# A three-block decoder on eight cores: retention, query product and P.V in plain float32 instead of split float32, with gates loaded earlier and a new order up to the softmax

## The diff under test

- Retention: q, k, v and the decayed scores are kept as float32 (`qk_f`, `v_f`, `s_f` with four buffers); scores and outputs are one plain matmul each instead of three, and their hi and lo copies are gone.
- Query product: plain float32 from `w_raw`, by token tile; the two `wq` pieces are no longer split, and the transposed rows are copied once (`yt`).
- P.V: plain float32, two heads of a pair alternate and write the two 64-row halves of one bank; `v_c` and `pt` are plain copies (`pt` one copy on ScalarE and two on VectorE per head), and the addition of halves is gone.
- Loads: the four gate pieces are issued ahead of the first FFN pieces; some late FFN pieces are issued earlier.
- Order: the mix, the projection, the last context values and the first softmax rows come in a new order; the memsets of the query buffers move forward, as these have a place of their own.

```diff
-LO_ON_POOL = (3, 5, 9, 11, 13, 15, 17, 19, 21, 23)
+LO_ON_POOL = (3, 5, 9, 11, 13, 15, 17, 19, 23)
+SPLIT = [n for n, p in enumerate(PIECES) if p[0] != "wq"]
...
-            load_piece(SLOTS + 4)
-            load_piece(SLOTS + 5)
+            for n in range(SLOTS + 4, 2 * SLOTS + 2):
+                load_piece(n)
...
-                if u >= 2:
-                    w = u - 2
-                    dve.wait_ge(qk_hi_done, w + 1)
...
-                    dve.tensor_tensor(out_, qk_sin[:, w % 2, :], raw(hi_), ALU.subtract).then_inc(qk_lo_done, 1)
...
             def scores(h):
...
-                    m = mm3(pe, P[:TT, mix_bank("s", h), cols], qk_hi[r, 1, c, key], qk_lo[r, 1, c, key], qk_hi[r, 0, c, s * TT:T], qk_lo[r, 0, c, s * TT:T])
+                    m = pe.matmul(P[:TT, mix_bank("s", h), cols], qk_f[r, 1, c, key], qk_f[r, 0, c, s * TT:T], start=True, stop=True)
...
             def outputs(h):
...
-                    m = mm3(pe, P[:TT, bank, cols], s_hi[:, h % 2, tile], s_lo[:, h % 2, tile], v_hi[:, 0, v], v_lo[:, 0, v], True, t == 0)
...
+                    pe.matmul(P[:TT, bank, cols], s_f[:, h % 4, tile], v_f[:, 0, v], start=True, stop=t == 0)
+                pe.matmul(P[:TT, bank, cols], s_f[:, h % 4, T:T + TT], v_f[:, 1, v], start=False, stop=True).then_inc(pv_done, 1)
...
+            def queries(t, blocks):
+                pe.wait_ge(b_yt, t + 1)
+                for b in blocks:
+                    n, cols = FIRST["wq"] + b // 2, slice((b % 2) * 128, (b % 2 + 1) * 128)
+                    pe.wait_ge(w_in[SLOT[n]], 16 * (ROUND[n] + 1))
                     for c in range(KC):
-                        m = mm3(pe, P[:, 4 + u, j * T:(j + 1) * T], hi[:, c, cols], lo[:, c, cols], yt_hi[:, c, :], yt_lo[:, c, :], c == 0, c == KC - 1)
...
+                        m = pe.matmul(P[:, 4 + t, b * TT:(b + 1) * TT], view(w_raw, n)[:, c, cols], yt[:, c, t * TT:(t + 1) * TT], start=c == 0, stop=c == KC - 1)
...
+            context_values(4)
+            turned_y(0)
+            queries(0, (0, 1))
+            turned_y(1)
+            queries(0, (2, 3))
+            queries(1, range(KC))
...
+            def cross_outputs(c, chunks):
+                if 1 <= c < KC - 1 and 0 in chunks:
+                    pe.wait_ge(o_copied, c)
+                o = slice((c % 2) * T, (c % 2 + 1) * T)
+                for s in chunks:
+                    for h in (2 * c, 2 * c + 1):
+                        rows = slice((h % 2) * DK, (h % 2 + 1) * DK)
                         if s % 2 == 0:
-                            pe.wait_ge(made, 3 * h + g + 1)
...
+                            pe.wait_ge(*pt_copied(h, s // 2))
+                        m = pe.matmul(P[rows, out_bank(c), o], v_c[:, s, h * DK:(h + 1) * DK], pt[:, h % 4, s // 2, (s % 2) * T:(s % 2 + 1) * T],
+                                      start=s == 0, stop=s == NST - 1)
```

More of the change, by code:

```diff
@@ L158, in build @@
                     [("pad_s", [128, 4 * (T + TT)], F32), ("nrm", [TT, 2, H, DV], F32)],
-                    [("s_lo", [TT, 2, T + TT], F32R), ("s_hi", [TT, 2, T + TT], F32R),
+                    [("s_f", [TT, 4, T + TT], F32),
                      ("xt_hi", [128, KC, T], F32R), ("xt_lo", [128, KC, T], F32R), ("pad_nrm", [128, 256], F32),
[L161 to L170, removed]
+                     ("qk_f", [128, 2, KC, T], F32), ("v_f", [TT, 2, 1024], F32), ("dmat", [TT, H, T], F32)],
+                    [("xn2", [TT, NT, D], F32), ("yt", [128, KC, T], F32)],
+                    [("o_f", [128, KC, T], F32), ("prob", [TT, 2, 2, SC], F32), ("pt", [ST, 4, 3, 2 * T], F32)])
+        xn, s_f, xt_hi, xt_lo, qk_f, v_f, dmat, nrm = (
+            ra[n] for n in ("xn", "s_f", "xt_hi", "xt_lo", "qk_f", "v_f", "dmat", "nrm"))
+        xn2, yt, prob, pt, o_f = (ra[n] for n in ("xn2", "yt", "prob", "pt", "o_f"))
         h_g, cn, cr, xq_t, cout = (ra[n] for n in ("h_g", "cn", "cr", "xq_t", "cout"))
@@ L211, in build @@
             "ln_stats", "ln_var", "ln_eps", "ln_rstd", "xn_done", "xt_full", "xt_hi_done", "xt_lo_done"))
[L212 to L217, removed]
+        (c_hi_done, c_lo_done, k_full, k_hi_done, k_lo_done, bv_full, bv_done) = (sem(n) for n in (
+            "c_hi_done", "c_lo_done", "k_full", "k_hi_done", "k_lo_done", "bv_full", "bv_done"))
+        (qk_full, qk_raw_done, qk_shuf, qk_sin_done, qk_cos_done, qk_rot) = (sem(n) for n in (
+            "qk_full", "qk_raw_done", "qk_shuf", "qk_sin_done", "qk_cos_done", "qk_rot"))
+        (v_full, v_done, s_full, s_mul, pv_done) = (sem(n) for n in ("v_full", "v_done", "s_full", "s_mul", "pv_done"))
         (gn_stats, gn_var, gn_eps, gn_rstd, gn_shift, nrm_act, nrm_dve, gate_full, gate_done, t_full) = (sem(n) for n in (
@@ L223, in build @@
             "f_abs", "wf_tot", "wf_scale", "wf_round", "wf_q", "wf_round_pool"))
[L224 to L227, removed]
+        (bo_in, b_stats, b_var, b_eps, b_rstd, b_xn, b_xbias, b_xt_full, b_yt, b_q_full, b_q_hi, b_q_lo) = (sem(n) for n in (
+            "bo_in", "b_stats", "b_var", "b_eps", "b_rstd", "b_xn", "b_xbias", "b_xt_full", "b_yt", "b_q_full", "b_q_hi", "b_q_lo"))
+        (sc_full, max_done, exp_done, pt_full, pt_act, pt_dve, o_full, o_copied) = (sem(n) for n in (
+            "sc_full", "max_done", "exp_done", "pt_full", "pt_act", "pt_dve", "o_full", "o_copied"))
         (r_inv, r_exp, r_full, r_done, on_f, on_hi_done, on_lo_done, z_full, x2_done) = (sem(n) for n in (
@@ L238, in build @@
         b1_split, b1_zero, b1_row_in, rr_zero = (sem(n) for n in ("b1_split", "b1_zero", "b1_row_in", "rr_zero"))
-        y_half, b_zero, w_lo_pool = (sem(n) for n in ("y_half", "b_zero", "w_lo_pool"))
+        y_half, w_lo_pool, q_zero = (sem(n) for n in ("y_half", "w_lo_pool", "q_zero"))
         RING = (6, 7, 4, 5)
@@ L268, in lo_made, with hi_made, unit @@
         def lo_made(n):
-            made = [m for m in range(n + 1) if (m in LO_ON_POOL) == (n in LO_ON_POOL)]
+            made = [m for m in SPLIT if m <= n and (m in LO_ON_POOL) == (n in LO_ON_POOL)]
             return (w_lo_pool if n in LO_ON_POOL else w_lo_dve), len(made)
+        def hi_made(n):
+            return w_hi_done, SPLIT.index(n) + 1
+        def unit(h, t):
+            return UNITS.index((h, t)) + 1
         def mix_bank(kind, i):
+            if (kind, i) == ("b", NST - 1):
+                return VALUES_BANK
             return RING[MIX.index((kind, i)) % 4]
@@ L397, in load_ffn @@
                 sp.dma_start(f_piece(n), w_ffn[n % (2 * NF)]).then_inc(f_in[F_SLOT[n]], 16)
-            for n in range(2 * SLOTS, FIRST["wq"]):
+            for n in range(2 * SLOTS + 2, FIRST["wq"]):
                 load_piece(n)
-            for n in range(NF, NF + 4):
+            for n in range(NF, NF + 2):
                 load_ffn(n)
@@ L404, in _ @@
                 load_piece(n)
-            for n in range(NF + 4, 2 * NF):
+            for n in range(NF + 2, 2 * NF):
                 load_ffn(n)
@@ L410, in _ @@
                 load_piece(n)
-            for i in (3, 4, 5, 6, 7, 11, 12):
+            for i in (3, 4, 5, 6, 7, 11, 12, 13, 14):
                 load_ffn(2 * NF + i)
@@ L422, in _ @@
             sp.dma_start(b2_b[:, :], b2.rearrange("(a n) -> a n", a=1).broadcast_to([TT, D])).then_inc(f_bias, 16)
-            for i in (8, 9, 13, 14, 10, 15):
+            for i in (8, 9, 10, 15):
                 load_ffn(2 * NF + i)
@@ L476, in _ @@
                     w_split_lo(9)
-            for n in (11, 13, 15, 17):
+            w_split_lo(11)
+            pool.wait_ge(qk_rot, 4)
+            for q in (q_hi, q_lo):
+                pool.memset(raw(q[:, :, :, :]), 0.0).then_inc(q_zero, 1)
+            for n in (13, 15, 17):
                 w_split_lo(n)
@@ L651, in q_split @@
+            def q_split(t):
+                act.wait_ge(b_q_full, t + 1)
+                act.wait_ge(q_zero, 2)
                 for j in range(2):
                     rows = slice(j * DK, (j + 1) * DK)
-                    act.activation(q_hi[rows, 2 * u:2 * u + 2, j, :], P[rows, 4 + u, 0:2 * T].rearrange("p (c t) -> p c t", c=2), ACT.Copy, scale=QK_SCALE).then_inc(b_q_hi, 1)
+                    act.activation(q_hi[rows, :, j, t * TT:(t + 1) * TT], P[rows, 4 + t, 0:KC * TT].rearrange("p (c t) -> p c t", c=KC), ACT.Copy, scale=QK_SCALE).then_inc(b_q_hi, 1)
@@ L659, in exp, with pt_copy, o_copy @@
                 act.activation(prob[:, h % 2, t, :], score_row(h, t), ACT.Exp, bias=negmax[:, t, h:h + 1], accum_out=rsum[:, t, h:h + 1]).then_inc(exp_done, 1)
-            def pt_split(h, g):
-                act.wait_ge(pt_full, 3 * h + g + 1)
-                if h >= 2:
-                    act.wait_ge(o_full, 3 * h - 5 + g)
-                act.activation(pt_hi[:, h % 2, g, :], P[:ST, prob_bank(h, g), 0:2 * T], ACT.Copy).then_inc(pt_hi_done, 1)
-            def o_half(h):
-                act.wait_ge(o_full, 3 * h + 3)
-                here, there = slice((h % 2) * DK, (h % 2 + 1) * DK), slice((1 - h % 2) * DK, (2 - h % 2) * DK)
```

(119 more changed lines are left out.)

212 lines of the change are left out of this document (82 added, 130 removed).

## The computation

```python
x = x + retention_block(ln(x))    # q, k: 8 heads of 64, xpos rotation; v: 8 heads of 128
#   s = (q @ k.T) * scale * decay_mask ; out = s @ v ; group norm
#   y = silu(h @ w_gated.T) * normed @ w_proj.T
x = x + cross_attention(ln(x), ctx)
#   q = ln(x) @ Wq ; k, v = ctx @ Wk, ctx @ Wv   (8 heads of 64, 750 keys)
#   out = softmax(q @ k.T / 8) @ v ; out @ Wo + bo
x = x + ffn(ln(x))                # 8-bit activations, ternary weights, 512 -> 2048 -> 512
#   weight scale = mean |w| of each weight; gelu between the two products
```

## The kernel as it stood

| | before |
|---|---|
| times of three runs | 204.37, 215.75, 216.66 us (median 215.75) |
| span of the profiled execution, slowest core | 201.5 us (cores: 196.6 to 201.5) |
| busy | PE 177.0 us (88%), DVE 143.8 (71%), ACT 133.7 (66%), POOL 71.4 (35%) |
| chain that ended last | PE 35%, DVE 18%, ACT 11%, DMA 9%, issue 4%, POOL 3% |
| L942 `pt_lo` on DVE | 24 times, mean 614 ns |
| L665 `pt_hi` on ACT | 24 times, mean 546 ns |
| L938 row maximum on DVE | 16 times, mean 932 ns |

### Profiler output for the unedited kernel

The page is one execution under the profiler, slowest core; times in us unless marked ns, Lnnn a source line. Parts: engine busy times, 40 slices in busy tenths (PEclk is TensorE's granted clock), DMA queues, the critical chain, the costliest instruction groups (busy, mean ns, idle before and its releaser), DMA issues.

```text
span 201.5 us, 3060 instructions; the slowest of 8 cores (196.6 to 201.5 us)
## 1 busy us (share of the span) xinstructions
PE 177.0 (88%) x1095; PEld 146.9 (73%) x1095; DVE 143.8 (71%) x274; ACT 133.7 (66%) x231; POOL 71.4 (35%) x70
## 2 busy tenths in 40 slices
PE   7779999977799999995991997999997999598992
PEld 7679998746799888763771986899986885265770
DVE  1479895989581687777457088899999765785951
ACT  4366833265965476668449558999987867739830
POOL 3820883546042052450058030000009705359310
PEclk9999999999969999999999799999999699879999
DMA  6999799989956602035599895333452999400003
GB/s 135 243 324 332 223 266 280 299 236 300 333 199 202 208 18 89 0 90 157 186 234 299 266 253 186 107 104 106 120 201 22 76 170 379 163 0 0 0 2 93
DMA packets 11919, 34.76 MB, mean 172 GB/s; under 512 B 1784, under 2 KB 3584, under 8 KB 11904
## 3 DMA queue, kind: packets, MB, share of 16 engines
q1 hardware_dynamic: 11152, 31.95, 55.9%
q10 hardware_dynamic: 752, 2.62, 4.3%
HBM read 34.08 MB, written 0.47 MB: 171 GB/s over the span
## 4 chain that ended last, share of the span: by engine, by line
PE 35%; DVE 18%; ACT 11%; DMA 9%; issue 4%; POOL 3%; SPq 0%; ACTq 0%; DVEq 0%; POOLq 0%
PE psum L68 8%; PE psum L69 6%; PE psum L70 6%; DMA f_raw<-in_w_ffn 5%; DMA w_raw<-in_w_split 4%; PE psum L1317 4%; DVE small L938 4%; PE psum L1411 3%; PE psum L1392 2%; PE psum L1332 2%; DVE pt_lo L942 2%; PE psum L1404 2%; ACT f_raw L611 2%; DVE w_lo L775 2%; ACT w_q L618 2%
## 5 line engine op out<-in xcount | busy, mean ns | idle before, releaser
L457 POOL TENSOR_TENSOR w_lo<-w_raw,w_hi 128x1024 fp32r<-128x1024 f32 (+1 forms) x10 | 24.8, 2484 | 69.6 <-ACT w_hi L552 69.6
L552 ACT ACTIVATE w_hi<-w_raw 128x1024 fp32r<-128x1024 f32 (+2 forms) x24 | 24.4, 1019 | 8.5 <-DMA w_raw<-in_w_split 8.5
L775 DVE TENSOR_TENSOR w_lo<-w_raw,w_hi 128x1024 fp32r<-128x1024 f32 (+1 forms) x14 | 19.2, 1371 | 11.2 <-ACT w_hi L552 11.2
L68 PE MATMUL psum<-xt_hi,w_hi 128*128 128x224 f32 x64 | 18.7, 293 | 2.6 <-DVE v_lo L815 1.3
L611 ACT ACTIVATE f_raw<-f_raw 128x1024 f32<-128x1024 f32 x16 | 16.8, 1050 | 4.0 <-DMA f_raw<-in_w_ffn 4.0
L69 PE MATMUL psum<-xt_lo,w_hi 128*128 128x224 f32 x64 | 18.2, 285 | 0.0
L70 PE MATMUL psum<-xt_hi,w_lo 128*128 128x224 f32 x64 | 18.2, 285 | 0.0
L938 DVE TENSOR_REDUCE small<-psum 112x1 f32<-112x750 f32 x16 | 14.8, 932 | 2.1 <-PE psum L70 2.1
L659 ACT ACTIVATE prob<-psum,small 112x750 f32<-112x750 f32 x16 | 14.2, 887 | 3.1 <-DVE small L938 2.5
L1317 PE MATMUL psum<-idn,prob 112*125 112x112 f32 x96 | 13.5, 283 | 2.8 <-DVE pt_lo L942 1.9
L68 PEld LDWEIGHTS psum<-xt_hi,w_hi 128*128 128x128 f32 x64 | 13.0, 203 | 3.4 <-DVE v_lo L815 2.0
(11 more groups left out here) (198 smaller groups left out, 529.1 us busy)
## 6 DMA issues: line engine op xcount, KB each, us to landing
f_raw<-in_w_ffn SPq DMA_DIRECT2D x23, 512.0 KB, 5.2
w_raw<-in_w_split SPq DMA_DIRECT2D x21, 512.0 KB, 8.6
f_raw<-in_w_ffn ACTq DMA_DIRECT2D x5, 512.0 KB, 4.5
w_raw<-in_w_ffn SPq DMA_DIRECT2D x4, 512.0 KB, 8.8
tab<-in_xpos SPq DMA_DIRECT2D x2, 896.0 KB, 10.7
dmat<-pw_scr SPq DMA_DIRECT2D x1, 784.0 KB, 10.9
w_raw<-in_w_split SPq DMA_DIRECT2D x2, 384.0 KB, 5.6
ctx_raw<-in_ctx_t SPq DMA_DIRECT2D x3, 188.0 KB, 5.6
```

The costliest lines, as they stand in the source:

```text
L68: pe.matmul(out, l_hi, r_hi, start=start, stop=False)
L457: pool.tensor_tensor(flat(w_lo, n), flat(w_raw, n), raw(flat(w_hi, n)), ALU.subtract).then_inc(w_lo_pool, 1)
L552: act.activation(flat(w_hi, n), flat(w_raw, n), ACT.Copy).then_inc(w_hi_done, 1)
L775: dve.tensor_tensor(flat(w_lo, n), flat(w_raw, n), raw(flat(w_hi, n)), ALU.subtract).then_inc(w_lo_dve, 1)
```

## Timing with the edit

Run time went down by 5.6%.

| | before | after |
|---|---|---|
| median of the runs | 211.19 us (204.37 to 216.66) | 198.34 us (192.41 to 205.6) |
| undisturbed runs | 204.37, 206.63 us | 192.41, 193.09 us |
| span of the profiled execution | 201.5 us | 191.3 us |

The ratio of the undisturbed runs is 0.9436, with a 95% interval of 0.9358 to 0.9514: the kernel is 5.6% faster. In some executions the cores of one die run at a lower clock (0.85 against 0.98) and the time is some 11 us longer, before and after alike; all comparisons here leave those executions out.

A forecast was written before the change was run, and what follows sets the result against it. TensorE was taken mostly to set the pace where the change acts; from 204.37 us, 3 + 3 + 4 + 1 + 2 + 1 = 14 us gave 190, set a little higher at 192 for slower executions, 8 in 10 between 184 and 203.

The forecast's parts named there:

- TensorE mostly sets the pace, and plain retention saves 3 us of it: Retention scores and outputs on TensorE: plain matmuls were to save 0.4 us a head, 3 us in all.
- The split steps of q, k and v leave the chain, 3 us: Chain before retention: split steps of q, k and v go, weight loads still bound part; 3 us saved.
- The query product costs about what the split one costs, starts 4 us early: Query product: 32 matmuls, 6.4 us; waits for the weight split and yt_lo go, tile 0 starts early; 4 us saved.
- The price of 0.23 us: Assumed TensorE cost of one plain float32 matmul with 128 moving columns, from 13 taking 3.15 us.
- P.V side by side, 1 us, and 2 us for copies that leave VectorE: P.V: two 64-column halves run side by side, 1 us saved; VectorE loses one copy a head and the addition, 2 us.
- the feared loss of 8 us: P.V: pairs run serially, +8 us; part of the strongest losing case, 209 us; slower was given 0.06.
- The lower clock that was feared with it: TensorE falls to its lower clock on longer float32 products; part of the same losing case, 209 us.
- The tail gains 1 us: Tail behind the softmax: hangs on the same quantising steps and moves along, with 1 us more saved.

## Review

### Why the prediction was right in sum and wrong in its terms

The prediction was 192 us, between 184 and 203, as a gain of 14 us from six terms. The kernel after took 192.41 and 193.09 us, against 204.37 and 206.63 before; the ratio of 0.9436 is 11.5 us of 204.4. The direction, the place (ahead of the softmax) and the size were right; the cause was only partly the one that was told, and that the sum came out this close is in part luck.

**The main cause.** The gain is made ahead of the softmax, where the kernel after is 9.3 us ahead on the median core, and it comes from TensorE waiting less, and from a clock that falls less, not from cheaper matmuls (TensorE is busy 173.7 us against 177.0). It has two steps:

- Plain retention, gates loaded first, and FFN scans moved behind the gates bring the first turned heads 4.5 us forward. Plain retention alone brings 3.4 of them and gained some 3 us in all; then ScalarE waited 8.9 us in all for weights from 40 to 60 us. The gate loads alone made the kernel 2% slower (ratio 1.0205): ScalarE then waited up to 3.89 us for FFN data in the middle of the copies of v.
- The order of the last heads lets that gain through: the statistics of the last four heads ahead of the first gating, their turning one half projection earlier, and the sum over FFN weights one later. Without that order the three early parts together measured 0.9975, nothing, since the moved scans hold up that sum: TensorE waits 2.51 us for one on every core, and on the slowest core the next twelve matmuls start 0.43 us apart instead of 0.23, at a lower granted clock. With the plain query product added they measured 0.9865; with the new order of the last heads added to that, 0.9618: 2.5 points, 5 us, of which some 0.5 us belongs to a move on VectorE in the same edit. Put back in the kernel after the change, the old order cost 3 us (195.66 to 197.97 us against 192.41 and 193.09), the 2.51 us wait came back, and ScalarE's wait for the statistics grew from 1.6 to 6.0 us.

So the order is worth 3 to 5 us, by what stands around it; which of the two steps is the larger depends on which is taken first. The two waits that it removes came and went together, and no run divides them.

The clock belongs to this. The cores' mean granted clock rose from 0.97 to 0.99 (medians), and cores with a like clock are 7.7 us apart (197.6 and 189.9 us at 0.979 to 0.984) to 8.9 us (196.3 and 187.4 us at 0.988 to 0.992), where the medians of the profiled cores are 11.4 us apart. Some 3 of the 11 us thus go with the clock; how much of them follows from the shorter waits was not tested.

What is left, from 0.9618 to 0.9436 or 3.7 us, is what that kernel lacked: plain P.V, plain context values with the new place of the last ones, and small moves. Alternating the two heads of a pair is 2.7 us of the span in the median of the cores; the rest was not divided further.

**Step by step.**

- "TensorE mostly sets the pace, and plain retention saves 3 us of it": scores cost 0.76 us a head against 0.74, outputs 0.66 against 0.94; together 0.26 us a head, 2.1 us.
- "The split steps of q, k and v leave the chain, 3 us": the mechanism was right. The third gate starts 4.3 us earlier, 2.3 us of them with plain retention alone; the reading missed that moving the loads and scans moves a wait to the projection.
- "The query product costs about what the split one costs, starts 4 us early": alone it gained 2.1 us (0.9897). A matmul of 112 columns took 0.22 us at the full clock, 7.1 us for the 32 and not 6.4, and on the slowest core, at a partly lower clock, 0.44 us for the first eight and 0.26 for the others, 9.8 us in all. The price of 0.23 us had been read off warm-up matmuls, and wrongly: a plain float32 matmul leaves two records, so that the row of 13 records in 3.15 us is six and a half matmuls, 0.43 us each after the first, though the granted clock shows 1.00 there. All 13 are in this row:

```profile
1.15 4.80 PE L1144 MATMUL psum<-ones 128*128 128x128 f32 x26 [1.15 <-POOL magic L436]
```

From 4.7 us on their records start 0.11 us apart and a matmul takes 0.22 us; that the misread price came out near it was luck. The wait for the turned rows did not go either: the product waits 2.46 us for them on the slowest core, before 2.26 us. The product started 13.5 us earlier after the change, 8.5 us of it inherited from the last turned heads, and of the lead 4.2 us were given back by the start of the softmax transposes (121.3 to 112.0 is 9.3).
- "P.V side by side, 1 us, and 2 us for copies that leave VectorE": from the first to the last softmax transposes it took 34.1 us before and 32.3 after, 1.8 us less, not 3. But the prices under it were wrong: alternating heads give 1.28 us for six matmuls and heads in turn 1.71, not 1.2 and 2.4, so that the feared loss of 8 us could not have come: with the heads in turn the cores were 2.7 us slower in the median. The lower clock that was feared with it did not come on the whole either: the mean granted clock rose.
- "The tail gains 1 us": it gained nothing. From the last softmax transposes to the last matmul it is 38.9 us before and 38.7 after.
- The failing step is one that had no term. The new order up to the softmax, in the diff and in its title, was given 0 us; it measured 3 to 5 us. Terms that were too large (plain retention's 3 us of TensorE time, which measured 2.1, the query product's 4, which measured 2.1, P.V's 3, which measured 1.8, and the tail's 1, which measured 0) hid that.

### What to carry to other kernels

Where every engine works in a fixed order, a gain made early reaches the end only if the next step in line is not held by another engine: after removing a wait, read which wait ends last one stage further on, put short work that many wait for (statistics) ahead of bulk work, and move a small sum behind work that does not need it. A wait of TensorE can cost more than its length: here the 2.51 us before the projection were followed, on the slowest core, by twelve matmuls at about half the rate, 2.4 us more. Loading one weight earlier loads another later: look for the engine that scans the later one in the middle of work that TensorE needs. And measure the parts together, since here the gate loads alone gave +2%, plain retention about -1.6%, the plain query product -1%, three early parts together nothing, and the whole -5.6%.

### What was unexpected in the hardware

- A plain float32 matmul's price did not follow its columns: 0.22 us with 112 moving columns (24 in 5.30 us) and with 128 (the last warm-up matmuls before the first product), both with 128 x 128 weights, and 0.285 us with 224 columns and 125 x 64 weights, all at the full granted clock. Three float32r matmuls of 224 columns and 128 x 128 weights took 0.33 us in the gate product of before (starts at 62.23 and 62.56).
- Two heads that write the two 64-row halves of a bank overlap when they alternate: 1.28 us against 1.71 for six matmuls, a factor of 1.34. The Trainium skill, "TensorE: Matmul & The Clock Gate", section "Measured speedup vs the span model", gives 2.38 times for three column tiles of 32; no run here has that form, and for two float32 halves of 64 the measured 1.34 stands.
- TensorE's clock: on the slowest core, after 2.46 us of waiting ahead of the query product, the granted clock was 0.50 from 97 to 102 us (1.2 GHz) and the first eight matmuls took 3.55 us (97.00 to 100.55), 0.44 us each. Another core waited 2.25 us at the same place and kept 1.00 (2.4 GHz): its first eight took 1.88 us (96.66 to 98.54), 0.235 us each. With the scans moved and the old order of the last heads, all eight cores waited 2.51 us ahead of the projection, and the granted clock from 88 to 109 us was 0.79 to 0.86.
